# Shared Toeplitz products in the convolution and Strassen's seven products in the last FFN half pass of an eight-core hybrid layer

## What was changed

In tiles 1 to 12 of the convolution, two blocks of 512 contraction rows (`a0`, `a1`) and two output groups share a product. GpSimd forms `a0 + a1` (`pair`) and differences of stretches of the table (`tdn`, `tup`). TensorE computes `(a0 + a1) * T` once for a pair of groups, ScalarE copies it out, GpSimd adds it to both groups in x, and each group's own products use the difference tables. A tile's products go from 144 to 120, and GpSimd does 3 + 6 additions of 128x512 a tile.

```diff
+    for i in SHARED:                                      # GpSimd
+        for b in range(3):
+            e.tensor_add(g.pair[b][:], t[:, 1024 * b:1024 * b + 512], t[:, 1024 * b + 512:1024 * b + 1024]).then_inc(g.s_pp, 1)
...
+            for og in (2 * a, 2 * a + 1):
+                e.tensor_add(x, x, g.part[n % 2][:]).then_inc(g.s_pa, 1)
...
-            for J in range(4 * og + 4):                   # TensorE
+            first = 4 * og - (og % 2) * 4 if i in SHARED else 0
+            if first:
+                for b in range(og // 2):
+                    d = og // 2 - b - 1
+                    tab, src = (g.tdn[d], 8 * b + 4) if og % 2 == 0 else (g.tup[d], 8 * b)
+                    for q in range(4):
+                        e.matmul(bank[:, :], g.lnT[i % 2][:, (src + q) * 128:(src + q + 1) * 128],
+                                 tab[:, 384 - 128 * q:896 - 128 * q], start=(b == 0 and q == 0), stop=False)
+            for J in range(first, 4 * og + 4):
...
+            if i in SHARED and og in (1, 3, 5):
+                a = og // 2 + 1
+                for b in range(a):
+                    for q in range(4):
+                        mm = e.matmul(PB[conv_bank(i, "sum", a)][:], g.pair[b][:, q * 128:(q + 1) * 128],
+                                      g.ttoep[:, lo:lo + 512], start=(b == 0 and q == 0), stop=(b == a - 1 and q == 3))
```

```diff
+    for n in range(32):                                   # VectorE, after the first FFN
+        step(e.tensor_sub(t[0], b12, b11, saturate=False))
+        step(e.tensor_sub(t[1], b22, t[0], saturate=False))
+        step(e.tensor_sub(t[2], b22, b12, saturate=False))
+        e.tensor_sub(t[3], b21, t[1], saturate=False).then_inc(g.s_cd, 1)
...
+    def product(og, st, p):                               # TensorE
+        for c in range(16):
+            mm = e.matmul(bank, z[:, c * 128:(c + 1) * 128], g.op[k][:, lo:lo + 256],
+                          start=(c == 0 and m in (1, 5, 6)), stop=(c == 15),
+                          skip_group_check=m in (2, 3, 4, 7))
+        mm.then_inc(g.s_acc, 1)
...
+    def finish_quarter(og, c, p):                         # VectorE
+        if c == 11:
+            step(e.tensor_mul(g.ctmp[:], bank, scale))
+        else:
+            if c == 12:
+                step(e.tensor_add(g.ctmp[:], bank, g.m6[p][:]))
+                step(e.tensor_add(g.ctmp[:], g.ctmp[:], g.m1[p][:]))
+            else:
+                step(e.tensor_add(g.ctmp[:], bank, g.m1[p][:]))
+                if c == 22:
+                    step(e.tensor_add(g.ctmp[:], g.ctmp[:], g.m5[p][:]))
+            step(e.tensor_mul(g.ctmp[:], g.ctmp[:], scale))
+        e.tensor_add(row, row, g.ctmp[:]).then_inc(g.s_ep, 1)
```

```diff
-            for cc in range(4):
-                q, c = divmod(4 * gi + cc, 8)
+        for cc in range(4):
+            for gi in gis:
+                q, c = gi % 4, 4 * (gi // 4) + cc
...
-        if M + 5 < 260:
-            load_r(M + 5)
+        while ahead <= min(M + (8 if M % 16 in (3, 7) and M < 240 else 5), 259):
...
-WASLOT = (6, 7, 8, 4, 5, 0, 1, 2)
+WASLOT = (6, 7, 8, 4, 5, 1, 2, 0)
```

More of the change, by code:

```diff
@@ L213, in declare @@
     g.s_ce = sem("s_ce")
+    g.s_cl = [sem(f"s_cl{k}") for k in range(2)]
+    g.s_cs = [sem(f"s_cs{k}") for k in range(2)]
+    g.s_cd = sem("s_cd")
+    g.s_sr = sem("s_sr")
+    g.s_mc = sem("s_mc")
+    g.s_td = sem("s_td")
+    g.s_pp = sem("s_pp")
+    g.s_ps = sem("s_ps")
+    g.s_pc = sem("s_pc")
+    g.s_pa = sem("s_pa")
     g.s_b1 = sem("s_b1")
@@ L264, in declare, with conv_uses, shared_count, conv_bank @@
     return g
+SHARED = range(1, 13)
+def conv_uses():
+    out = []
+    for i in range(NI):
+        for og in range(NOG):
+            out.append((i, "out", og))
+            if i in SHARED and og in (1, 3, 5):
+                out.append((i, "sum", og // 2 + 1))
+    return out
+def shared_count(i, a):
+    return 3 * (i - 1) + a
+CONV = conv_uses()
+def conv_bank(i, kind, k):
+    return CONVB[(CONV.index((i, kind, k)) + 4) % 5]
 def bfv(g, bank, lo, n):
@@ L496, in sync_prog @@
         for og in range(NOG):
+            if i == 13 and og == 1:
+                e.wait_ge(g.s_cv, 8 * 13)
+                e.wait_ge(g.s_pa, 72)
+                load_bias(0)
             if i >= 1 and og == 1:
@@ L540, in sync_prog, with store_combination @@
     e.wait_ge(g.s_bn, 128)
+    def store_combination(n):
+        e.wait_ge(g.s_cd, n + 1)
+        e.dma_start(out=g.w_cmb.ap()[n // 4, n % 4], in_=g.cmb[n % 2][:]).then_inc(g.s_cs[n % 2], 16)
+    e.wait_ge(g.s_ep, 128)
+    e.wait_ge(g.s_lq, 32)
+    e.wait_ge(g.s_tp, 64)
+    for k in range(RING):
+        e.wait_ge(g.s_sd[k], 16 * first_uses(k))
+    for n in range(32):
+        og, gr = divmod(n, 4)
+        if n >= 2:
+            e.wait_ge(g.s_cd, n - 1)
+        e.dma_start(out=g.sgn_lo[n % 2][:], in_=g.w_sgn.ap()[og, gr]).then_inc(g.s_cl[n % 2], 16)
+        e.dma_start(out=g.sgn_hi[n % 2][:], in_=g.w_sgn.ap()[og, gr + 4]).then_inc(g.s_cl[n % 2], 16)
+        if n >= 1:
+            store_combination(n - 1)
+    store_combination(31)
     e.wait_ge(g.s_fin, 64)
     load_bias(16)
-    for M in range(128, 133):
+    for M in range(128, 136):
         load_r(M)
+    ahead = 136
     for M in range(128, 256):
@@ L557, in sync_prog @@
     e.wait_ge(g.s_bn, 256)
-    for M in range(256, 384):
+    for M in range(256, 320):
         og, i = r_index(M)
-        if M % 8 == 7 and M < 383:
+        if M % 8 == 7:
             e.wait_ge(g.s_bu, M - 128 + 1)
@@ L566, in sync_prog, with load_row, store_row, row_stored @@
                     in_=g.rch[M % 4][:]).then_inc(g.s_st[M % 4], 16)
-        if M >= 257 and M + 3 < 384:
+        if M >= 257 and M + 3 < 320:
             slot_stored(M - 1)
             load_r(M + 3)
-    for M in range(380, 384):
-        slot_stored(M)
+    def load_row(og, p, h):
+        s, P = tile2(8 + 2 * p + h)
+        e.dma_start(out=(g.row2[p] if h else g.rch[p])[:], in_=g.r_scr.ap()[2 * P + s, og]
+                    ).then_inc(g.s_rl[4 * h + p], 16)
+    def store_row(og, p, h):
+        s, P = tile2(8 + 2 * p + h)
+        e.dma_start(out=g.x_out.ap()[s, P * 128:(P + 1) * 128, og * 512:(og + 1) * 512],
+                    in_=(g.row2[p] if h else g.rch[p])[:]).then_inc(g.s_st[4 * h + p], 16)
+    def row_stored(og, p, h):
+        e.wait_ge(g.s_st[4 * h + p], 16 * ((16 if h else 64) + og + 1))
+    for p in range(4):
+        slot_stored(316 + p)
+        load_row(0, p, 0)
+    e.wait_ge(g.s_acc, 320)
+    for p in range(4):
+        load_row(0, p, 1)
+    for og in range(8):
+        for p in range(4):
+            e.wait_ge(g.s_ep, evicted(og, 12, p))
+            store_row(og, p, 0)
+        if og < 7:
+            for p in range(4):
+                row_stored(og, p, 0)
+                load_row(og + 1, p, 0)
+            e.wait_ge(g.s_bu, 192 + 8 * (og + 1))
+            load_bias(25 + og)
+        for p in range(4):
+            e.wait_ge(g.s_ep, evicted(og, 21, p))
+            store_row(og, p, 1)
+        if og < 7:
+            for p in range(4):
+                row_stored(og, p, 1)
+                load_row(og + 1, p, 1)
+    for p in range(4):
+        row_stored(7, p, 0)
+        row_stored(7, p, 1)
 def pool_prog(e, g):
@@ L710, in pool_prog @@
         e.dma_start(out=g.sgn[k][:], in_=g.w_sgn.ap()[og, gr]).then_inc(g.s_sd[k], 16)
+    for w in range(64):
+        og, u = divmod(w, 8)
+        k = RINGP[w % RING]
+        if u == 3 and og < 7:
+            load_ocs(25 + og)
+        if w < RING:
+            fo, fg = divmod(54 + w, 8)
+            if fg < 7:
+                e.wait_ge(g.s_wf, 112 + 7 * fo + fg + 1)
+            else:
+                e.wait_ge(g.s_acc, 256 + 8 * (fo + 1))
+        else:
+            e.wait_ge(g.s_acc, operand_done(w - RING))
+        if u in (0, 1, 3, 4):
+            gr = (0, 2, 0, 4, 6)[u]
+            e.dma_start(out=g.op[k][:].rearrange("p (a f) -> p a f", a=2),
+                        in_=bass.AP(g.w_sgn, (8 * og + gr) * 262144, [[2048, 128], [262144, 2], [1, 2048]])
+                        ).then_inc(g.s_sd[k], 16)
+        else:
+            c = (2, 5, 6, 7).index(u)
+            e.dma_start(out=g.op[k][:].rearrange("p (a f) -> p a f", a=4),
+                        in_=bass.AP(g.w_cmb, og * 2097152 + 1024 * c, [[4096, 128], [524288, 4], [1, 1024]])
+                        ).then_inc(g.s_sd[k], 16)
 def act_prog(e, g):
@@ L768, in ln2, with part_copy @@
         rstd(g.s_var2, i + 1, 8 * i, g.lnst)
+        if i + 1 in SHARED:
+            part_copy(i + 1, 1)
         normalise_x(i, 8 * i, g.lnst, ln2_event(i))
+    def part_copy(i, a):
+        n = shared_count(i, a)
+        e.wait_ge(g.s_ps, n)
+        if n > 2:
+            e.wait_ge(g.s_pa, 2 * (n - 2))
+        e.copy(g.part[n % 2][:], PB[conv_bank(i, "sum", a)][:]).then_inc(g.s_pc, 1)
     def route_exp(kk):
@@ L956, in act_prog @@
                 nq.up()
-    V = ffn_units(2)
+    V = [u for u in ffn_units(2) if u[1][0] < 8]
```

(90 more changed lines are left out.)

341 lines of the change are left out of this document (242 added, 99 removed).

## The program it belongs to

```python
x = x + s4_conv(layernorm(x))        # causal convolution along the 4096 channels, plus D * u
x = x + ffn(layernorm(x))
x = x + attention(layernorm(x))      # over a sequence axis of length 2
x = x + ffn(layernorm(x))            # the same weights again

def s4_conv(u):                       # K has 4096 taps, computed from the S4 parameters
    y = irfft(rfft(u, n=2 * 4096) * rfft(K, n=2 * 4096), n=2 * 4096)[..., :4096]
    return y + D[0] * u

def ffn(x):                           # 8 experts, 4096 x 4096 weight, only its sign is used
    routing = softmax(x @ gate_w.T, axis=1)
    in_scale, out_scale = routing @ in_channel_scale, routing @ out_channel_scale
    return x * in_scale @ sign(weight).T * out_scale + bias
```

## Where the time went without the edit

| | |
|---|---|
| time, three runs | 3950.86, 3961.13, 4429.96 us (median 3961.13) |
| time of the profiled execution | 3947.47 us |
| its span (slowest core) | 3945.9 us |
| spans of the 8 cores | 3925.5 to 3945.9 us |
| granted TensorE clock, mean of each core | 0.991 to 0.995 |
| busy: TensorE, VectorE, ScalarE, GpSimd | 97%, 38%, 19%, 14% |
| DMA traffic | 579.07 MB, mean 147 GB/s |
| chain that ended last | TensorE 87%, DMA 7%, VectorE 2% |

### Its profile

The page is one execution under the profiler, slowest core; times in us unless marked ns, Lnnn a source line. Parts: engine busy times, 40 slices in busy tenths (PEclk is TensorE's granted clock), DMA queues, the critical chain, the costliest instruction groups (busy, mean ns, idle before and its releaser), DMA issues.

```text
span 3945.9 us, 55839 instructions; the slowest of 8 cores (3925.5 to 3945.9 us)
## 1 busy us (share of the span) xinstructions
PE 3824.7 (97%) x20064; PEld 1786.2 (45%) x20216; DVE 1483.6 (38%) x2406; ACT 750.3 (19%) x968; POOL 553.2 (14%) x765
## 2 busy tenths in 40 slices
PE   5999999999999998999999999999999999999999
PEld 3555544444444444444444444444444444444444
DVE  5666654333434444001222222322355334432323
ACT  3444443333111104000000000000043111100000
POOL 0000001122111010000000024535500101011010
PEclk9999999999999998999999999999999999999999
DMA  5888878888544447444444456867764444343332
GB/s 149 197 198 200 201 161 184 184 198 185 184 152 155 152 147 221 70 79 75 75 74 74 75 106 162 183 170 176 201 213 140 143 147 153 121 121 113 115 122 96
DMA packets 365357, 579.07 MB, mean 147 GB/s; under 512 B 162050, under 2 KB 163394, under 8 KB 363042
## 3 DMA queue, kind: packets, MB, share of 16 engines
q1 hardware_dynamic: 271250, 314.15, 26.9%
q0 software_dynamic: 59536, 194.23, 25.9%
q10 hardware_dynamic: 34304, 67.12, 5.3%
HBM read 517.88 MB, written 151.00 MB: 170 GB/s over the span
## 4 chain that ended last, share of the span: by engine, by line
PE 87%; DMA 7%; DVE 2%; issue 2%; POOL 1%; ACT 1%; SPq 0%; ACTq 0%; DVEq 0%; POOLq 0%
PE PB L1509 42%; PE PB L1583 19%; PE PB L1479 11%; PE PB L1704 10%; DMA rch<-r_scr 4%; PE PB L1443 2%; DMA rq<-r_scr 2%; PE PB L1523 1%; PE PB L1458 1%; POOL wtmp L651 1%; DMA ring<-wffn_pk 1%; DVE rch L1304 0%; PE PB L1723 0%; ACT lnb L850 0%; DVE rch L1193 0%
## 5 line engine op out<-in xcount | busy, mean ns | idle before, releaser
L1509 PE MATMUL PB<-sgn,act 128*128 128x512 fp8e4 x6144 | 1365.8, 380 | 1.9 <-DVE act L1153 1.0
L1509 PEld LDWEIGHTS PB<-sgn,act 128*128 128x128 bf16 x6144 | 586.8, 98 | 703.2 <-issue 21.1
L1583 PE MATMUL PB<-act,wa 128*128 128x512 bf16 x3584 | 780.1, 379 | 1.6 <-DMA wa<-wqkv_pk 1.4
L1583 PEld LDWEIGHTS PB<-act,wa 128*128 128x128 bf16 x3584 | 350.6, 98 | 424.7 <-issue 3.5
L1479 PE MATMUL PB<-ttoep,lnT 128*128 128x512 bf16 (+3 forms) x2243 | 464.6, 362 | 7.5 <-ACT ttoep L790 2.7
L1704 PE MATMUL PB<-ring,act 128*128 128x512 bf16 x1999 | 453.3, 384 | 16.6 <-DVE rch L1304 13.4
L1509 PE MATMUL PB<-half,act 128*128 128x512 fp8e4 x2048 | 454.7, 381 | 0.0
L1186 DVE TENSOR_TENSOR PB<-PB,osc 128x512 f32<-128x512 f32 x256 | 177.7, 694 | 584.6 <-PE PB L1509 584.6
L806 ACT CAST osc<-PB 128x512 bf16<-128x512 f32 x250 | 129.9, 595 | 1174.2 <-PE PB L1458 1174.2
L1479 PEld LDWEIGHTS PB<-ttoep,lnT 128*128 128x128 bf16 x2304 | 218.6, 98 | 247.5 <-issue 7.6
L1704 PEld LDWEIGHTS PB<-ring,act 128*128 128x128 bf16 x2048 | 199.3, 99 | 253.8 <-issue 25.7
(11 more groups left out here) (143 smaller groups left out, 2142.8 us busy)
## 6 DMA issues: line engine op xcount, KB each, us to landing
rch<-r_scr SPq DMA_DIRECT2D x384, 256.0 KB, 4.5
r_scr<-rch SPq DMA_DIRECT2D x256, 256.0 KB, 4.7
wa<-wqkv_pk POOLq DMA_DIRECT2D x112, 512.0 KB, 5.1
xb<-x_in SPq DMA_DIRECT2D x16, 2048.0 KB, 12.5
r_scr<-xb SPq DMA_DIRECT2D x128, 256.0 KB, 3.5
ring<-wffn_pk POOLq DMA_DIRECT2D x64, 512.0 KB, 14.1
rh<-r_scr ACTq DMA_DIRECT2D x32, 1024.0 KB, 6.5
rq<-r_scr ACTq DMA_DIRECT2D x64, 512.0 KB, 6.0
```

What stands on the lines that cost most here:

```text
L1509: mm = e.matmul(PB[b][:], z[:, c * 128:(c + 1) * 128], w[:, cc * 512:(cc + 1) * 512], start=(c == 0), stop=(c == CH - 1))
L1583: mm = e.matmul(PB[a_order(h, hp) % 6][:], g.wa[a_slot(n)][:, cc * 128:(cc + 1) * 128], mov, start=(c == 0), stop=(c == CH - 1))
```

## Expected

The prediction took TensorE to bound the kernel where the change acts. Its terms, 45 + 43 - 5 + 12 = 95 us off about 3955 us, gave 3860 us, range 3822 to 3902.

## On the chip

Run time went down by 2.6%.

The changed kernel takes 3848.45 us (median; before 3955.99 us). Over the executions that can be compared its time is 0.9739 of the time before, with a 95% interval of 0.9698 to 0.9781: faster, by 2.6%.

The account below looks back on a forecast made before the run.

Parts of the forecast that it names:

- Strassen's products: Last half pass of the second FFN: 2048 matmuls become 3584 of half width, 43 us less, with 5 us given for stalls.
- the two main parts: Convolution and last half pass: fewer products save 45 us, half-width products 43 us, less 5 us for stalls.
- the small parts: Set-up, scale products side by side, transposes and projection loads: perhaps 12 us saved together.
- Sharing in the convolution: Convolution, 12 tiles: 24 of 144 products go, 64 us at 222 ns, of which 45 us is taken.
- The prediction's warning about the DMA engines: Convolution: a tile would take 27 us, but its DMA work is already about 26.5 us, 0.80 to 0.85 of the time.
- The weight combinations run in VectorE's idle time: Attention: the weight combinations run in VectorE's idle time; no cost was put in the sum.
- The prediction's other side: Convolution tiles and short matmuls: hand-over stalls and waits for evictions eat both gains and more, 3990 us; no separate chance given.

## Looking back

### Why the prediction was right, and where its terms were not

The predicted time, 3860 us, lies 12 us above the measured 3848, and the direction was right. The main cause of the outcome is the one named: TensorE bounds the kernel (busy for 97% of the span before), and it has less to stream; its busy time fell by 121.6 us. With the sharing undone the convolution took 503.4 us in place of 466.5, and with Strassen's products undone the second FFN took 967 us in place of 938; together they are 66 of the 106 us that the median span lost. The preparation of the weight combinations takes 17 of these back, so that the two main parts gave 49 us where 83 were predicted, and the small parts about 59 us where 12 were. That the sum came out is luck: the two misses cancelled.

**Sharing in the convolution: 45 predicted, 37 measured.** The step was: 24 products a tile and 12 tiles at 222 ns are 64 us, of which DMA traffic and hand-overs leave 45. The distance was a little too long: where only full-width matmuls run, 465 stand in 100 us, 215 ns each, so that 62 us were to be had, of which 25 were lost. The prediction's warning about the DMA engines was right, but for another reason than their load as a whole. Their share went from 0.80 to 0.85 of the time to 0.90 to 0.93, but what delayed TensorE is that in the shorter tile the transposes of the next tile are issued 6 us behind a 2 MB load of rows, which then takes another 4 us or so: those issued while it was in flight took 8.3 us, those after it 4.4, as before. TensorE waited 7 to 22 us by core for them. With the rows' loads cut to a quarter the wait vanished and the stage took 10 us less; issuing the transposes 2 us earlier made them slower (10.1 us) and brought nothing that stands out of the 3 us by which this stage repeats itself. Behind this lies a second limit, seen as short waits for the routing that VectorE prepares (9.8 us once the load no longer hides them). VectorE was 80% busy there and waited 50 us for GpSimd's additions; which of the two it is was not tested. The remaining 5 us or so are not settled.

**Strassen's products: 38 predicted, 29 measured.** The step was: the half pass takes 455 us, its new products 412, and stalls 5. The old half pass took 456 us from its first product to the end, as predicted, although at 215 ns its products are only 440 of them: the output scales' products and 7 us behind the last matmul make up the rest. The new one took 424 in place of 417. Its products took less than estimated, 403 us (112.6 ns each); the stalls were twice their size, 10.6 us, nearly all in waits for VectorE's quarters, and the scales' products and 8 us behind the last matmul, which the 412 did not hold, come on top. Another 3 us were lost before it, where TensorE waits 2.9 us for VectorE at the change from one half pass to the other. VectorE's short instructions took 0.425 us, as estimated from the full-width ones.

**"The weight combinations run in VectorE's idle time": this step failed.** They cost 17 us. VectorE did have the idle time: with its 128 subtractions alone, without the loads and stores, TensorE's wait was 1.1 us and the stage as long as without the pass. What it did not have was its loads in time. The pass needs 16 MB in and 16 MB out beside the attention's own weights, the DMA engines stood at 0.93 of the time, VectorE waited 73 us for loads that were only two buffers deep, and the pass ended at 1775 us, 19 us after TensorE had stopped for want of VectorE's next result (it waited 21 us there, 11 us on the core least hit). So Strassen's net gain was about 12 us, a tenth of the whole.

**The small parts: 12 predicted, about 59 measured.** This is what the stages lost beyond the two main parts (12.6 us in the convolution, 13.6 in the second FFN, 5.1, 14.9 and 17.9 in set-up, first FFN and projection) less the 5 us that the attention got with the moved transposes. The scale products alone gave about 15 us, of a term that the prediction only named: laid in two places of the partitions, the 1024 products took 64.3 us of busy time in place of 84.4. The set-up gave 5 us, the first FFN 15 (a wait of 8.7 us for normalised rows went, part of it into the attention, where such a wait grew from 6.4 to 13.0 us), and the projection 18 (its wait of 13.2 us for VectorE, behind row loads, went). The mean granted clock rose from 0.99 to 1.00 in the first FFN and from 0.98 to 0.99 in the projection. How these 38 us split over the small parts was read from the traces and not tested.

The prediction's other side, hand-overs that eat both gains, did not come: TensorE's gaps in the convolution grew from 5 to 26 us of some 470 on core 0, the slowest of the changed kernel.

### What to carry to other kernels

A saving in products is worth its count times the distance of matmuls in a window where nothing else runs; busy time over the count of a group that others interrupt overstates it (222 against 215 ns here). Work put on an idle engine also needs its data: look at the DMA share of that stretch, and at when the next engine needs that one, before calling it free. When a stage gets shorter, look at what is issued just ahead of a transfer that the next tile needs: here it was a large load for a later tile, and moving it behind the transposes, which no run tried, is the next thing to test. Small products with few contraction rows are worth laying out over different partition groups, the cheapest 15 us of this change.

### What the runs showed of the hardware

- A subtraction of 128x1024 FP8 elements on VectorE took 1.225 us. The f32 additions took 0.425 us for 256 elements and 0.68 for 512, 1.0 ns an element more, which gives an estimate of 1.2 us for 1024: the narrow type brought no speed here.
- TensorE's granted clock fell to 0.50 within a 21 us wait, and was back at 1.00 in the second window of 10 us after it.
- A DMA transpose (0.5 MB) took 4.4 us in the median from issue to landing when no large load stood ahead of it, at a DMA share of 0.90 to 0.93 as at 0.80 to 0.85 (4.6 us). Issued 6 us behind a 2 MB load still in flight it took 8.3 us, 3.5 us behind it 10.1 us, and in no case did it land before the load.
- With the DMA engines at 0.9 of the time the eight cores spread by 20 us over one stage of 470; with a quarter of the traffic gone, by 2 us.
